# A graph layer with a residual norm: half of each column block's loads issued by ScalarE's queue

## The edit

Each part of a column block was four loads, one for each quarter q, all issued by SyncE. Now SyncE issues quarters 0 and 1 (partitions 0 to 63), and ScalarE issues quarters 2 and 3 (partitions 64 to 127) on its own queue, at points in its program: both parts of block 4 ahead of the copies of the fourth turned tile, both parts of block 8 between two of the bank saves of the first segment, and the two parts of block 12 behind `s_high(16)` (with a wait for the end of step 15) and behind `z_high(10)`. What is loaded, and to where, is the same.

```diff
--- before.py
+++ after.py
@@ -250,19 +250,21 @@
         def block(ap, k):
             return ap[bass.ts(k, P), :]
 
+        def block_quarter(first, part, q):
+
+            c0 = first * P + P * q
+            dst = AT[Q * q:Q * (q + 1), first * N:(first + 4) * N].rearrange(
+                "p (b e) -> p b e", e=P)[:, part * HALF // Q:(part + 1) * HALF // Q, :]
+            return dst, adj[part * HALF:(part + 1) * HALF, c0:c0 + P].rearrange("(b r) c -> r b c", r=Q)
+
         ctx_block = ctx.enter_context(nc.Block())
 
 
         @ctx_block.sync
         def _(sp):
             def load_block(first, part):
-                rows = slice(part * HALF, (part + 1) * HALF)
-                for q in range(4):
-                    c0 = first * P + P * q
-                    dst = AT[Q * q:Q * (q + 1), first * N:(first + 4) * N].rearrange(
-                        "p (b e) -> p b e", e=P)[:, part * HALF // Q:(part + 1) * HALF // Q, :]
-                    src = adj[rows, c0:c0 + P].rearrange("(b r) c -> r b c", r=Q)
-                    sp.dma_start(dst, src).then_inc(block_in[first, part], 16)
+                for q in range(2):
+                    sp.dma_start(*block_quarter(first, part, q)).then_inc(block_in[first, part], 16)
 
             def load_col(t):
                 sp.dma_start(col[t][:, :, :], adj[:, t * P:(t + 1) * P].rearrange("(r p) c -> p r c", p=P)
@@ -429,6 +431,10 @@
                     ins = nc.scalar.activation(half_place(ATH[i % 2], n, natural), src, ACT.Copy)
                 ins.then_inc(ath_done, 1)
 
+            def load_half_block(first, part):
+                for q in (2, 3):
+                    act.dma_start(*block_quarter(first, part, q)).then_inc(block_in[first, part], 16)
+
             def ln_root(m):
                 act.wait_ge(var_ready, m + 1)
                 nc.scalar.activation(ln[:, m % 2, 1:2], ln[:, m % 2, 0:1], ACT.Sqrt).then_inc(lroot_done, 1)
@@ -450,6 +456,8 @@
             degree_root(2)
             s_high(2)
             z_high(2)
+            load_half_block(4, 0)
+            load_half_block(4, 1)
             for n in range(CHUNKS):
                 copy_turned(3, n)
             degree_root(3)
@@ -465,6 +473,8 @@
             save_part(0, 4)
             save_part(0, 5)
             save_part(0, 6)
+            load_half_block(8, 0)
+            load_half_block(8, 1)
             s_high(7)
             save_part(0, 7)
             degree_root(4)
@@ -494,11 +504,14 @@
             degree_root(8)
             z_high(8)
             s_high(16)
+            act.wait_ge(prod_done, step_end(Z_LAST[7]))
+            load_half_block(12, 0)
             degree_root(9)
             z_high(9)
             s_high(17)
             degree_root(10)
             z_high(10)
+            load_half_block(12, 1)
             s_high(18)
             degree_root(11)
             s_high(19)
```

## What the kernel has to compute

```python
def adjacent_mat(adj):
    adj = adj + jnp.eye(adj.shape[0], dtype=adj.dtype)
    deg = jnp.sum(adj, axis=1)
    dinv = jnp.where(deg > 0, deg ** (-0.5), 0.0).astype(adj.dtype)
    return dinv[:, None] * adj * dinv[None, :]

# x is 2048 x 512, A is 2048 x 2048, both float32
adj = adjacent_mat((A + A.T) * 0.5)
y = A @ adj
y = y @ x
x = _layernorm(x + y, axis=-1)      # eps 1e-5
```

## Baseline

| what | value |
|---|---|
| time, median of 2 runs | 391.99 us (390.91 to 393.07) |
| span of the profiled execution | 394.5 us |
| TensorE (PE) busy | 371.9 us, 94% |
| VectorE (DVE) busy | 240.9 us, 61% |
| ScalarE (ACT) busy | 118.4 us, 30% |
| all DMA on one queue (q1) | 46.67 MB, 51.3% of 16 engines' span |
| chain that ended last | PE 75%, DMA 10%, DVE 7%, SPq 4%, ACT 2% |
| TensorE waiting for VectorE, 60 to 215 us | 9.1 us, of it 3.0 us between 68 and 72.1 us |
| column block loads issued | at 26.9 to 47.7, 69.0 to 92.7, and 118.0 to 135.1 us |

### Profiler output for the unedited kernel

The page is one execution under the profiler, slowest core; times in us unless marked ns, Lnnn a source line. Parts: engine busy times, 40 slices in busy tenths (PEclk is TensorE's granted clock), DMA queues, the critical chain, the costliest instruction groups (busy, mean ns, idle before and its releaser), DMA issues.

```text
span 394.5 us, 4403 instructions
## 1 busy us (share of the span) xinstructions
PE 371.9 (94%) x1664; PEld 305.0 (77%) x1664; DVE 240.9 (61%) x469; ACT 118.4 (30%) x212; POOL 31.6 (8%) x59
## 2 busy tenths in 40 slices
PE   6979999799999999698999999999999999999993
PEld 6867887587888778586888888888888888888882
DVE  1588837767687993756749915735454444555554
ACT  3546701236223312232156521222212222112210
POOL 1000001420065200152000000000000000000000
PEclk9999999899999999899999999999999999999998
DMA  7999999999999939860011000310011111111102
GB/s 216 337 345 230 204 206 228 211 202 204 231 228 203 209 52 218 181 160 1 2 27 53 1 2 1 108 53 27 28 53 53 55 53 54 55 53 53 51 28 83
DMA packets 43220, 46.94 MB, mean 119 GB/s; under 512 B 1600, under 2 KB 34368, under 8 KB 41280
## 3 DMA queue, kind: packets, MB, share of 16 engines
q1 hardware_dynamic: 43200, 46.67, 51.3%
HBM read 42.47 MB, written 4.19 MB: 118 GB/s over the span
## 4 chain that ended last, share of the span: by engine, by line
PE 75%; DMA 10%; DVE 7%; SPq 4%; ACT 2%; issue 1%; DVEq 0%; ACTq 0%
PE bank L962 15%; PE bank L961 15%; PE bank L960 15%; PE bank L912 10%; PE bank L906 9%; PE bank L909 9%; DMA strip<-in_adj 5%; SPq L265 3%; DMA AT<-in_adj 3%; DMA col<-in_adj 3%; DVE strip L560 2%; DVE AT L557 1%; PE bank L879 1%; DVE SL L616 1%; ACT SH L394 1%
## 5 line engine op out<-in xcount | busy, mean ns | idle before, releaser
L960 PE MATMUL bank<-UH,ATH 128*128 128x512 f32 x256 | 99.6, 389 | 0.0
L961 PE MATMUL bank<-UL,ATH 128*128 128x512 f32 x256 | 99.6, 389 | 0.0
L962 PE MATMUL bank<-UH,ATL 128*128 128x512 f32 x256 | 99.6, 389 | 0.0
L912 PE MATMUL bank<-ZH,SL 128*128 128x512 f32 x232 | 92.2, 397 | 5.7 <-DVE SL L616 5.7
L909 PE MATMUL bank<-ZL,SH 128*128 128x512 f32 x232 | 92.0, 396 | 2.8 <-DVE ZL L622 2.8
L906 PE MATMUL bank<-ZH,SH 128*128 128x512 f32 x232 | 91.8, 396 | 0.6 <-DVE part L634 0.6
L794 DVE TENSOR_TENSOR ATL<-AT,ATH 128x512 fp32r<-128x512 f32 x64 | 41.4, 688 | 72.1 <-ACT ATH L429 72.1
L429 ACT ACTIVATE ATH<-AT 128x512 fp32r<-128x512 f32 x64 | 36.9, 623 | 84.5 <-PE bank L962 80.7
L912 PEld LDWEIGHTS bank<-ZH,SL 128*128 128x128 f32 x232 | 44.4, 191 | 17.2 <-DVE SL L616 8.1
L560 DVE SCALAR_TENSOR_TENSOR strip<-strip,AT 128x2048 f32<-128x2048 f32 (+1 forms) x19 | 37.1, 1955 | 32.0 <-DMA strip<-in_adj 24.2
L960 PEld LDWEIGHTS bank<-UH,ATH 128*128 128x128 f32 x256 | 48.1, 188 | 10.0
(11 more groups left out here) (53 smaller groups left out, 210.6 us busy)
## 6 DMA issues: line engine op xcount, KB each, us to landing
strip<-in_adj SPq DMA_DIRECT2D x15, 1024.0 KB, 12.2
AT<-in_adj SPq DMA_DIRECT2D x24, 512.0 KB, 10.3
XZ<-in_x SPq DMA_DIRECT2D x18, 256.0 KB, 8.5
xr<-in_x SPq DMA_DIRECT2D x16, 256.0 KB, 2.7
out<-outr SPq DMA_DIRECT2D x16, 256.0 KB, 2.0
col<-in_adj SPq DMA_DIRECT2D x3, 1024.0 KB, 10.0
col<-in_adj SPq DMA_DIRECT2D x4, 256.0 KB, 5.3
strip<-in_adj SPq DMA_DIRECT2D x4, 256.0 KB, 5.9
```

The costliest lines, as they stand in the source:

```text
L912: nc.tensor.matmul(banks[b][:, :], wl, ZH[zs][:, :], start=False, stop=stop).then_inc(prod_done, 1)
L960: nc.tensor.matmul(bank[:, :], wh, UH[:, k, :], start=opens and n == 0, stop=False)
L961: nc.tensor.matmul(bank[:, :], wh, UL[:, k, :], start=False, stop=False)
L962: last = nc.tensor.matmul(bank[:, :], wl, UH[:, k, :], start=False, stop=ends)
```

## On the chip

Slower: a run takes 3.0% more time than it did.

The changed kernel takes 403.79 us, median of 2 runs (403.33 to 404.25), against 391.99 us: a ratio of 1.030, 95% interval 1.023 to 1.038, so 11.8 us slower. The profiled executions have spans of 402.4 and 394.5 us. Some runs of a kernel take over 1.5% longer than its fastest; the medians in this document are of all runs, the ratios and their intervals leave such runs out, and the costs in us of the experiments are worked out from the ratios, at 392 us.

A forecast was written before the change was run, and what follows sets the result against it. The prediction took TensorE to bound the kernel (371.9 of 394.5 us busy). Its sum was 392 - 5 + 6.5 + 1.7 + 3 + 3 + 1.5 + 2, about 405 us, range 396 to 414.

The forecast's parts named there:

- the hold at 31 us: Block 4's four issues hold ScalarE ahead of the fourth turned tile's copies: plus 6.5 us, 10 if the rate stays 207 GB/s.
- The rate of two queues: Quarters move at 207 GB/s, other loads at 344; two queues writing different partitions may well come near the higher rate.
- The 5.2 us of a free queue: Four quarters issued into a free queue took 0.93, 1.82 and 2.49 us, 5.2 in all; basis for the hold.
- The lowered clock behind the gap: After TensorE's gap at 31 us, a lowered clock costs about 1.7 us.
- The gain: Faster loading shortens the 3.0 us wait near 70 us, 1.7 us of lowered clock, about 1 us elsewhere: 5 us.
- Block 8: A 5 to 6.5 us stall ahead of the last bank save, needed at about 51.6 us: plus 3 us.
- Block 12: Late root and z_high of tile 9 delay step 17: plus 3 us; s_high(18) plus 1.5; another lowered clock plus 2.
- The way to "not slower": Issues on ScalarE's queue take about 0.5 us each, holding it 2 us: 390 us; chance within 2% 0.17, faster 0.04.

## Looking back

### Why the prediction was right, and where its terms were not

**The main cause.** ScalarE is held while it issues the third and fourth quarter (a load of 512 KB) of block 4, directly ahead of the copies of the fourth turned tile, for which TensorE waits. In the changed kernel it was held 12.7 us (30.33 to 43.08), and TensorE waited 13.1 us with nothing else to do. With block 4 alone split over the two queues the kernel took 401.16 us against 392.62, a ratio of 1.024, so this block by itself makes 9.3 us; with only its first two quarters on ScalarE the kernel took 392.14 us, a ratio of 0.994 (0.988 to 1.001), no slowdown. The forecast named this stall as its largest term and had the direction right. That the total also came out (405 us forecast, range 396 to 414; 403.79 measured) is partly luck: one term was too small by 5.5 us (the hold at 31 us), and two were too large by 5.0 us together (blocks 8 and 12). Below, the lag is how much later the same instruction comes in the profiled execution of the changed kernel than in that of the kernel before.

**The rate of two queues (missed).** The forecast said that quarters for different partitions on two queues may well come near the 344 GB/s of the mixed loads. From 31 to 38 and from 38 to 43 us, with both queues loading quarters, the DMA engines moved 180 and 218 GB/s; in the same stretches of the kernel before one queue moved 213 and 206. The DMA share was 1.20 with two queues and 1.19 and 1.21 with one, so one queue already kept the 16 engines as busy. The Trainium skill, page "DMA: Bandwidth & Descriptors", section "Issuing engines are not separate DMA queues", says that DMAs started by different engines run on the same 16 DMA engines and interleave; this trace agrees in that a second queue added neither rate nor share, while the turns in which the two queues interleaved were long (last section). The 344 GB/s came from a stretch that mixes columns in pieces of 512 bytes with strips of long rows, and is no rate for quarters. The pieces of 512 bytes are not what makes a quarter slow: from 12 to 13 us of the kernel before, 569 pieces of 512 bytes of a column tile, which goes to all 128 partitions, moved at 291 GB/s at a DMA share of 1.20. Whether it is the 32 partitions that a quarter writes, or the order of its pieces, was not tried.

**The hold at 31 us (mis-sized).** Forecast 6.5 us, with 10 us if the rate stayed at 207 GB/s; measured 12.7. The rate did stay, and ScalarE's queue was not served at first: its third issue waited from 31.4 us, and until 35 us all 0.59 MB moved were SyncE's; at 38 us, shortly before the issue was through, its queue had moved 0.26 MB and SyncE's 0.93 MB. That the hold depends on the other queue is shown, not argued: with only block 4 split the hold was 11.4 us; with SyncE's own quarters held back in addition until ScalarE's were issued it fell to 5.2 us, TensorE's wait fell from 11.75 to 5.4 us, and the kernel took 393.80 us instead of 401.16. The 5.2 us of a free queue, which the forecast read from four issues of SyncE, was exact. The lowered clock behind the gap was forecast at 1.7 us, and the lag grew by 1.8.

**The gain (right size, wrong mechanism).** Forecast 5 us by faster loading, nearly all at the 3.0 us near 70 us in which TensorE of the kernel before waits for operands that hang on loads, and the lowered clock behind it; the lag fell by 4.8 us by the end of step 15, although 0.9 us of new wait stands in between. But the loads were no faster: TensorE came 13.8 us late, so the strip and the quarters of block 4 were there before it. The wait also vanished in the kernel whose SyncE quarters were held back, where TensorE was 5.4 us late; with two quarters on ScalarE's queue and no delay it was still 2.6 us, and 1.9 us in a kernel that loads block 4 as before. So the gain is a refund of the stall at 31 us, and its size came out by luck.

**Block 8 (over-sized).** Forecast a hold of 5 to 6.5 us and 3 us lost; measured 4.6 us and a wait of 0.9 us. The forecast took the place at its old time, 46.5 us. The stall at 31 us had moved it to 60 us, where SyncE's queue was nearly idle (31 packets against 1611 of ScalarE's from 60 to 65 us), so that 0.9 us of wait remained. With block 8 alone split the place stayed at 46 us, the hold was 13.5 us, TensorE waited 9.8 us for the saved bank and the kernel took 399.05 us, 6.8 us more than before. This is also why the three blocks alone (9.3, 6.8 and 3.3 us, in all 19.3) cost more than the 11.8 us that they cost together.

**Block 12 (wrong path, over-sized in all).** Forecast 3 us because the z_high of tile 9 (ScalarE's scaled rows of z) comes late and step 17 with it, 1.5 us for s_high(18), and 2 us of lowered clock. The lag of TensorE grew by 3.6 us in all, 2.35 of wait and the rest at a lowered clock (0.87 for 12.3 us), and with block 12 alone split the kernel took 395.70 us, 3.3 more by the ratio of 1.008. The late root of the degree of tile 9 is right: it stands behind a wait for step 15 that ScalarE did not have before. But the path from it to TensorE is VectorE's order: the reciprocal of tile 9 comes ahead of `s_low(16)`, the low part of the operand of step 16 (SL). In the kernel with block 12 alone split VectorE waited 2.66 us for the root; in that kernel and in the changed one TensorE waited 2.35 us for SL in step 16, one step sooner than forecast. Steps 17 and 18 then found their operands with waits of 0.4 us at most, since they were due later too.

**The way to "not slower".** It was that each issue takes about 0.5 us. At 31 us that holds for the first two (0.38 and 0.58 us) and not for the third and fourth (7.0 and 4.7 us in the changed kernel).

### What to carry to other kernels

An engine that computes in order pays for a DMA not by its transfer but by the time its queue takes to accept it, and that grows with what all queues have in flight: put on it only as many loads as are accepted at once (at 31 us two of 512 KB in pieces of 512 bytes), and none ahead of an instruction for which the bottleneck waits. A wait that such a load brings with it holds the engine too: at block 12 the wait for step 15 and two issues, 1.1 us together, cost 3.3 us. Before loads are split over two queues, ask whether the queue or the 16 DMA engines are full; here one queue already had a DMA share of 1.20 with these loads, and the second queue only divided what there was. Price each place at the time at which it will come after the change, with what will then be in flight, since one early stall can hide the next.

### What the runs showed of the hardware that was not expected

- On ScalarE's queue, two issues of 1024 pieces of 512 bytes were accepted in 0.38 and 0.6 us at 31 us in every kernel that has them there, even beside a loaded SyncE queue. The third and fourth took 1.7 and 2.4 us beside an otherwise free SyncE queue, and 7.0 and 4.7 us beside a loaded one. Two is no fixed number: at 60 us of the changed kernel the four took 0.32, 1.55, 0.32 and 2.02 us.
- Two loaded queues took long turns and did not share: ScalarE's two accepted quarters stood from 31.3 us, but until 35 us SyncE's queue moved 1117 pieces and ScalarE's none; from 38 to 40 us ScalarE's moved 807 and SyncE's 25. The page "DMA: Bandwidth & Descriptors" of the Trainium skill, section "Queues, rings and completion order", says that each DMA engine goes round-robin between its queues by whole packets, several descriptors each. The turns measured here are much longer than that, and no run here shows why.
- Two queues writing different halves of the partitions moved no more than one queue that wrote them one quarter (32 partitions) after another: 180 and 218 GB/s against 213 and 206 in the same stretches.
